# GpSimd's products du x B in two operations of 1024 columns instead of four of 512

### What does this kernel compute?

```python
xz = xf @ W_in
xp, z = (xz[..., :DIN], xz[..., DIN:])
xs = jnp.concatenate([xp, xp[:, ::-1]], axis=0)
x_dbl = xs @ W_x
...
delta = jax.nn.softplus(dts + b_dt)

def step(hst, inp):
    d_t, u_t, B_t, C_t = inp
    dA = jnp.exp(d_t[:, :, None] * A)
    hst = dA * hst + (d_t * u_t)[:, :, None] * B_t[:, None, :]
    y_t = jnp.einsum('bdn,bn->bd', hst, C_t)
    return (hst, y_t)
...
y = y1 + y2[:, ::-1]
y = y * jax.nn.gelu(z, approximate=False)
y = y @ W_out
```

### What does the change do?

The loop over four blocks becomes a loop over two halves. Each half is one operation over the two blocks that one of du's loads brings (1024 columns in place of 512), and counts two on `g_done` when it ends. Where the products of the next tile's group 0 wait for the new `brep`, each half waits for the later of its two blocks. The order on the engine, the buffers and every other wait stay as they are.

```diff
             def products(T, gi, more, b_free):
-                for q in range(BLKS):
-                    if q % 2 == 0:
-                        pool.wait_ge(du_in[q // 2], T.at(16 * GROUPS, 16 * more + 16))
+                for half in range(2):
+                    two = slice(2 * half, 2 * half + 2)
+                    pool.wait_ge(du_in[half], T.at(16 * GROUPS, 16 * more + 16))
                     if b_free is not None:
-                        pool.wait_ge(misc_free, T.at(PER, b_free + q))
-                    nc.gpsimd.tensor_tensor(g[:, gi % 2, q, :], du_s[:, q, :], brep[:, q, :],
-                                            ALU.mult).then_inc(g_done, 1)
+                        pool.wait_ge(misc_free, T.at(PER, b_free + (2 * half + 1)))
+                    nc.gpsimd.tensor_tensor(g[:, gi % 2, two, :], du_s[:, two, :], brep[:, two, :],
+                                            ALU.mult).then_inc(g_done, 2)
```

### Where does the old version spend its time?

How to read it: one execution, slowest core, us unless ns; L and a number is a source line. 1 busy time by engine, 2 the same in 40 slices (tenths; PEclk the granted TensorE clock), 3 DMA queues, 4 the chain that set the end, 5 groups by cost and what they waited for, 6 DMA issues and landing times. The chain is left out here.

```text
span 8829.2 us, 88425 instructions
## 1 busy us (share of the span) xinstructions
PE 6603.6 (75%) x15536; PEld 2388.2 (27%) x15536; DVE 7170.0 (81%) x14849; ACT 3476.5 (39%) x4939; POOL 5727.5 (65%) x4570
## 2 busy tenths in 40 slices
PE   6677666799766666679976666767997666676799
PEld 1111111255211111125511111112551111111355
DVE  6999999854699999985479999998547999999853
ACT  4444444222444444422244444442234444444222
POOL 6888888320688888832068888882207888888220
PEclk6666666899666666689966666668996666666899
DMA  5565666200566656620056665661005665666100
GB/s 144 158 169 162 163 162 168 71 9 15 137 166 164 164 160 166 166 65 9 17 141 170 163 164 160 167 166 54 9 17 152 168 164 160 166 164 164 46 9 19
DMA packets 363914, 1072.66 MB, mean 121 GB/s; under 512 B 43056, under 2 KB 61880, under 8 KB 361400
## 3 DMA queue, kind: packets, MB, share of 16 engines
q1 hardware_dynamic: 363448, 1068.36, 44.4%
HBM read 992.69 MB, written 75.50 MB: 121 GB/s over the span
## 5 line engine op out<-in xcount | busy, mean ns | idle before, releaser
L484 POOL TENSOR_TENSOR arena<-arena 128x512 f32<-128x512 f32 x2048 | 2575.2, 1270 | 763.1 <-DVE arena L1414 282.9
L493 POOL TENSOR_TENSOR arena<-arena 128x512 f32<-128x512 f32 x2048 | 2718.3, 1358 | 370.2 <-DMA arena<-scr 365.8
L999 ACT ACTIVATE p_six<-arena,a_neg 128x512 f32<-128x512 f32 x1536 | 1032.6, 685 | 2202.6 <-DVE p_six L1386 1367.8
L618 PE MATMUL p_six<-arena,w_spread 32*128 32x512 f32 x1024 | 860.2, 932 | 471.4 <-DVE arena L1333 471.3
L637 PE MATMUL p_y<-arena,gather 128*32 128x512 f32 x4096 | 801.9, 868 | 38.6 <-POOL arena L484 37.6
L1374 DVE TENSOR_TENSOR p_six<-p_six,arena 128x256 f32<-128x256 f32 x2048 | 771.9, 423 | 3.5 <-POOL arena L493 3.5
L1379 DVE TENSOR_TENSOR arena<-p_six,arena 128x256 f32<-128x256 f32 x2048 | 763.8, 414 | 0.0
L529 POOL TENSOR_TENSOR arena<-img 128x320 f32 (+1 forms) x256 | 193.1, 792 | 821.3 <-DVE st L1529 475.0
L612 PE MATMUL p_misc<-arena,copy_b 32*128 32x512 f32 x512 | 529.3, 1134 | 198.7 <-ACT arena L981 193.4
L1358 DVE TENSOR_TENSOR p_six<-p_six,arena 128x512 f32<-128x512 f32 x512 | 356.2, 696 | 359.3 <-ACT p_six L999 274.4
L529 POOL TENSOR_TENSOR arena<-arena 128x320 f32 (+1 forms) x128 | 93.4, 762 | 854.6 <-PE p_six L828 690.5
(11 more groups left out here) (174 smaller groups left out, 12751.9 us busy)
## 6 DMA issues: line engine op xcount, KB each, us to landing
arena<-scr SPq DMA_DIRECT2D x1536, 512.0 KB, 4.8
arena<-scr SPq DMA_DIRECT2D x512, 256.0 KB, 5.1
scr<-arena SPq DMA_DIRECT2D x448, 128.0 KB, 3.5
xt<-in_x_pair SPq DMA_DIRECT2D x64, 256.0 KB, 4.8
arena<-in_x SPq DMA_DIRECT2D x4, 4096.0 KB, 12.4
out<-arena SPq DMA_DIRECT2D x32, 512.0 KB, 2.7
wx<-in_block SPq DMA_DIRECT2D x8, 1920.0 KB, 8.5
c_dsc<-in_dsc SPq DMA_DIRECT2D x1, 768.0 KB
```

The costliest lines, as they stand in the source:

```text
L484: nc.gpsimd.tensor_tensor(S[:, gi % 2, q, :], S[:, gi % 2, q, :], crep[:, buf, q, :], ALU.mult).then_inc(w_ready, 1)
L493: nc.gpsimd.tensor_tensor(g[:, gi % 2, q, :], du_s[:, q, :], brep[:, q, :], ALU.mult).then_inc(g_done, 1)
L618: mm(dec[:, q, :], w_spread[QS[q], gi % GPH, :], delta[QS[q], buf, gi // GPH, :], start=True, stop=True).then_inc(delta_mm, 1)
L999: fn(dec[:, q, :], src, ACT.Exp, scale=a_neg[:, gi:gi + 1]).then_inc(exp_done if q else exp0_done, 1)
```

### What were the times without the change?

| | before |
|---|---|
| time, median of 3 runs | 8825.56 us (8822.13 to 8830.97) |
| the profiled execution's own time | 8831.0 us |
| its span | 8829.2 us |
| VectorE busy | 7170.0 us (81%) |
| TensorE busy | 6603.6 us (75%) |
| GpSimd busy | 5727.5 us (65%) |
| ScalarE busy | 3476.5 us (39%) |
| granted TensorE clock, mean | 0.729 |

### What was expected?

VectorE was taken to set the pace in the state-space stage, with GpSimd's products in its shadow. Earlier du loads (4 us counted) against first-group waits (4 us at most) summed to minus 2 to 4 us: 8822 us, range 8800 to 8838.

### Did it help?

Run time went up by 2.2%.

The changed kernel takes 9021.78 us (median of 4 runs, 9017.71 to 9023.96), against 8826.26 us (8822.13 to 8830.97) for the kernel before: ratio 1.0221, 95% interval 1.0203 to 1.0239. It is 195.5 us slower. The forecast was no change.

The account below looks back on a forecast made before the run.

Parts of the forecast that it names:

- GpSimd gets shorter, by 0.3 us a group or 150 us in all: State-space stage, GpSimd's products: two operations of 1024 columns replace four of 512, 150 us less over 512 groups.
- What GpSimd gains turns into waiting for VectorE: GpSimd before the S product that waits for L1414: nearly all the gain becomes idle time, 0.73 us for 0.43.
- VectorE's own operations stay as they are: State-space stage, VectorE: unstated assumption that its operations keep their durations; the prediction gave it no term or size.
- the sum: Whole kernel: earlier du loads, counted as 4 us gained, against at most 4 us lost; net minus 2 to 4 us.
- VectorE's own waits don't grow: VectorE at a group's start: its 359.3 us of waits are named for ScalarE and issue, not for GpSimd.
- 4 us in the images' first groups: Each image's first group waits for two blocks instead of one: 1.08 us more, four times, 4 us at most.
- Slower if those who wait for block 0 alone are on the path: ScalarE's copies of brep: 1.08 us in 60 turns, 65 us, about 8890 us; chance of slower 0.07.

### Why was the prediction wrong?

The main cause: in one group of each tile VectorE runs three `scalar_tensor_tensor` steps with both tensor inputs in SBUF, and each that meets a GpSimd operation in progress stands still until that operation has ended. Widening GpSimd's operation from 512 columns (1.27 us) to 1024 (2.35 us) took the three steps from 4.81 to 6.62 us together, in 60 tiles 109 of the 195 us, on the engine that sets the pace. With the wide products in this one group alone the kernel took 8986.27 us against 8830.98, and with the wide products everywhere but in this group 8834.64.

- **GpSimd gets shorter, by 0.3 us a group or 150 us in all.** Right in a plain group, one without the three steps: two products of 1024 take 4.67 us where four of 512 took 4.95, 0.28 us less, or 143 us over 512 groups. The products' busy time fell by 263.6 us (2718.3 to 2454.7). The other 120 us are no faster work: in the group with the three steps the products stood less in their turn, and spread over 5.64 us instead of 7.91.
- **What GpSimd gains turns into waiting for VectorE.** Right for the plain groups: away from the turn of the tiles all groups changed by at most 0.12 us, apart from the one with the three steps and the one behind it. The idle time before the S products rose from 763.1 to 1137.8 us, but 243.8 of these 374.7 us are the wait for VectorE's L1391, nearly all in the group with the three steps, 5.60 us for 1.53 each time. This is VectorE's delay and no gain of GpSimd; 131 us remain for the rest. The lines' waits, before and then after (us in total, times):

```profile
  DVE arena L1391: 108.1, 64
```

```profile
  DVE arena L1391: 351.9, 64
```

- **VectorE's own operations stay as they are.** This was the step that failed, and the prediction never stated it: the sum had terms for waits on semaphores only, and none for what two engines do to each other while both run. A busy operation was taken for one that works. The profile before had the sign of it in three places: the products' mean of 1358 ns over a median of 1272, with a maximum of 2265; four products in 7.91 us in the group with the three steps; and the three steps at 1.57 to 1.63 us where the same lines take 1.22 to 1.28 us in the executions with nothing beside them. So 0.34 to 0.40 us a step was already lost, and how long GpSimd's operation still runs is what sets the loss. The kernel's other operations of VectorE in the stage's chain have one input in PSUM; they take the same time beside either form (L1379 0.74 us the pair).
- **The standstill lasts to the end of the operation.** With one product of 2048 columns, 4.52 us long and begun 0.78 us ahead, the first step took 4.82 us, which is 3.74 us to the product's end and 1.08 us more. With 1024 columns it took 2.65 us, which is 1.57 and 1.08. By the Trainium skill, "SBUF — State Buffer", section "Who interferes with whom", a VectorE instruction with two SBUF inputs contends with a GpSimd instruction that reads SBUF, and the port pair that the two engines share is an exclusive lock. The trace agrees: beside a product of 4.52 us the step took 4.82 us, 3.60 more than the 1.22 it takes alone.
- **VectorE's own waits don't grow.** Apart from 4 us in the images' first groups the sum had no term for one; also wrong, as a follow-up. In the group after the one with the three steps VectorE waits for a matmul (L608) behind the sum of y, 130.1 us in all after 74.6: 55.5 us more. TensorE did the eight matmuls ahead of it in 1.88 us at a granted clock of 0.50 (1.2 GHz), in 1.06 us at 1.00 (2.4 GHz) before. Its idle time right before the sum of y is nearly the same (2.56 us, and 2.49 before the change); what differs is the idle time ahead of its matmuls L603 one group earlier, 6.79 us after 4.51, while ScalarE waited for VectorE's lengthened group. The wait came back to 68.7 us with the narrow products restored in the group with the three steps, and was 123.3 us with only that group's products wide, so it is a consequence of the standstill. That it goes by way of the clock is read from the rows; no run changed the clock by itself. Which delay meets which clock is open: with one product of 2048 columns the idle time ahead of L603 was longer still, 7.22 us, and the wait only 102.9 us.
- **Slower if those who wait for block 0 alone are on the path.** This was given as the way to lose, with 65 us for ScalarE's copies of brep. It did not happen. The profile of the kernel after puts 58.0 us of ScalarE's idle time, 57 times, down to the products, but this names only what ended last:

```profile
1057.30 4.67 POOL L493 TENSOR_TENSOR arena<-arena 128x1024 f32<-128x1024 f32 x2
1059.88 2.07 PE L612 MATMUL p_misc<-arena,copy_b 32*128 32x512 f32 x2
1061.99 0.60 ACT L981 ACTIVATE arena<-p_misc 128x512 f32<-128x512 f32 x1 [0.94 <-POOL arena L493]
```

The copy needs the first of the two products, which had ended 2.3 us before it in all 57 cases, and the matmul L612, which had ended 0.04 us before it. What did appear is the reverse, the second product at the turn waiting for ScalarE's copy: 132.1 us, on an engine with slack. With this wait in place (139.8 us) and only the products of the group with the three steps narrow, the kernel took 8834.64 us, ratio 1.0002 (0.9992 to 1.0011).

By groups the loss of 195 us is: 109 us for the three steps, 55 us for the wait for TensorE behind them, and some 30 us near the turn of the tiles. The last part is not fully settled. The tiles are worked in a loop of two a turn. The group at the end of a turn is 0.8 us longer with the wide products there, in 24 places, and returns to 13.33 us with narrow ones; a tile's second group is 0.3 us longer (12.46 for 12.14). But with narrow products beside the three steps alone, that second group took 11.89 us and made up for more than half of the loop's end; why it doesn't in the changed kernel was not found.

### What carries over to other kernels?

Before making an operation of GpSimd longer, list what VectorE runs beside it, and mark the operations with both tensor inputs in SBUF: each may stand for the rest of GpSimd's operation, so the merged operation is paid for by its length and the saving (here 0.28 us a group, on an engine with slack) must be set against that. Compare the duration of one line where the neighbour is idle with that where it is busy: a fixed difference inside a busy time is a wait that no list of waits shows. Where such operations run only in one part of the loop, keep GpSimd's operations short there alone.

### What was not expected of the hardware?

- A step of 1024 float32 columns with two SBUF inputs took 1.22 us alone and ended 1.08 us after GpSimd's operation, whether this had 1024 or 2048 columns; GpSimd's next operation stood in its turn, and took 3.34 us at most where 2.36 is the median.
- Merging two operations of GpSimd saved little: two of 1024 in 4.67 us against four of 512 in 4.95, and one of 2048 in 4.52.
- A delay of 1.8 us on VectorE came with a stretch of TensorE's lower clock one group later (0.50 where it had been 1.00), and VectorE's wait there grew by half as much again (0.9 us).
